# Both halves of the query projection in one step of the attention loop, and the output transposes two steps later

## The diff under test

The q projection, both halves, is done in step 2, and the rotation that reads it on DVE follows in step 2. The transposes of a_sb, and ACT's copy of them, go from step 1 to step 3, and from the upper to the lower half of misc. The layer-norm statistics on DVE go from step 2 to step 5. Waits are fitted to the new order.

```diff
@@ DVE body
-                    if p == 3 and there(n, c, 2):
+                    if p == 2 and there(n, c, 2):
                         rope_parts("q", n, c)
...
-                    if p == 2 and there(n, c, 3):
+                    if p == 5 and there(n, c, 3):
                         stats_of(n, 3)
@@ ACT body
                     if p == 1 and there(n, c, 0):
                         act.wait_ge(s["m_turned"], n + 1)
-                        if there(n, c, -2):
-                            act.wait_ge(s["a_turned"], n - 1)
...
-                    if p == 1 and there(n, c, -2):
+                    if p == 3 and there(n, c, -2):
                         act.wait_ge(s["a_turned"], n - 1)
                         wait_count(act, s["y_projected"], n - 2)
-                        nc.scalar.copy(a_t[:], misc[:, D:2 * D]).then_inc(s["a_taken"], 1)
+                        nc.scalar.copy(a_t[:], misc[:, 0:D]).then_inc(s["a_taken"], 1)
@@ PE body
-                        project("k", 0, 2, c_in[(c + 2) % RING][:])
-                        project("k", 1, 2, c_in[(c + 2) % RING][:])
-                    if p == 1 and (there(n, c, 0) or there(n, c, -2)):
+                        project("k", n, c, 2, c_in[(c + 2) % RING][:])
+                    if p == 1 and there(n, c, 0):
                         if there(n, c, 2):
                             pe.wait_ge(s["k_roped"], n + 3)
-                        if there(n, c, -2):
+                        else:
                             pe.wait_ge(s["o_normed"], 2 * (n - 1))
...
-                    if p == 1 and there(n, c, -2):
-                        for h in range(2):
-                            last = nc.tensor.transpose(misc[:, D + h * P:D + (h + 1) * P], a_sb[:, h, :, :], ident[:])
-                        last.then_inc(s["a_turned"], 1)
                     if p == 2 and there(n, c, 2):
...
-                        if there(n, c, -2):
-                            pe.wait_ge(s["a_taken"], n - 1)
                         pe.wait_ge(s["xn_ready"], n + 3)
-                        project("q", 0, 0, xn[:])
-                    if p == 3 and there(n, c, 2):
-                        project("q", 1, 0, xn[:])
+                        project("q", n, c, 0, xn[:])
+                    if p == 3 and there(n, c, -2):
+                        if there(n, c, 2):
+                            pe.wait_ge(s["q_roped"], n + 3)
+                        elif there(n, c, 0):
+                            pe.wait_ge(s["m_taken"], n + 1)
+                        pe.wait_ge(s["o_normed"], 2 * (n - 1))
+                        for h in range(2):
+                            last = nc.tensor.transpose(misc[:, h * P:(h + 1) * P], a_sb[:, h, :, :], ident[:])
+                        last.then_inc(s["a_turned"], 1)
```

More of the change, by code:

```diff
@@ L454, in _, with project @@
             pe.wait_ge(consts_in, 3 * 16)
[L456 to L459, removed]
+            def project(a, n, c, at, rhs):
+                for t in range(2):
+                    last = nc.tensor.matmul(misc[:, t * D:(t + 1) * D], w_in[:, at + t, :], rhs,
+                                            start=True, stop=True)
+                last.then_inc(s[a + "_projected"], 1)
             def scores(c, p):
@@ L538, in body @@
                         pe.wait_ge(c_loaded[(c + 2) % RING], 16 * uses(c, i, 2))
-                        project("k", 0, 2, c_in[(c + 2) % RING][:])
-                        project("k", 1, 2, c_in[(c + 2) % RING][:])
-                    if p == 1 and (there(n, c, 0) or there(n, c, -2)):
+                        project("k", n, c, 2, c_in[(c + 2) % RING][:])
+                    if p == 1 and there(n, c, 0):
                         if there(n, c, 2):
                             pe.wait_ge(s["k_roped"], n + 3)
-                        if there(n, c, -2):
+                        else:
                             pe.wait_ge(s["o_normed"], 2 * (n - 1))
-                    if p == 1 and there(n, c, 0):
                         pe.wait_ge(s["m_split"], n + 1)
@@ L558, in body @@
                             pe.wait_ge(s["k_roped"], n + 3)
+                        pe.wait_ge(s["xn_ready"], n + 3)
+                        project("q", n, c, 0, xn[:])
[8 more added lines that the diff above has]
+                        last.then_inc(s["a_turned"], 1)
+                    if p == 4 and there(n, c, -1):
                         if there(n, c, -2):
                             pe.wait_ge(s["a_taken"], n - 1)
-                        pe.wait_ge(s["xn_ready"], n + 3)
-                        project("q", 0, 0, xn[:])
-                    if p == 3 and there(n, c, 2):
-                        project("q", 1, 0, xn[:])
-                    if p == 4 and there(n, c, -1):
-                        if there(n, c, 2):
+                        else:
                             pe.wait_ge(s["q_roped"], n + 3)
-                        else:
-                            if there(n, c, 0):
-                                pe.wait_ge(s["m_taken"], n + 1)
-                            pe.wait_ge(s["a_taken"], n - 1)
                         pe.wait_ge(s["o_taken"], 2 * (n - 1) + 1)
```

## The computation

```python
x = x + jnp.tanh(g_xattn[0]) * _L0_xattn_ref(_layernorm(x, axis=-1), ctx_2048, Wq, bq, Wk, bk, Wv, bv, Wo, bo)
...
# inside _L0_xattn_ref: 8 heads of 8 channels, 256 positions
q = _rope(_proj(Wq, bq, x), 4); k = _rope(_proj(Wk, bk, c), 4); v = _proj(Wv, bv, c)
scores = jnp.einsum('bhqd,bhkd->bhqk', q, k) / jnp.sqrt(jnp.float32(kc))
p_attn = jax.nn.softmax(scores, axis=-1)
out = jnp.einsum('bhqk,bhkd->bhqd', p_attn, v)
return _proj(Wo, bo, out)
```

## The kernel as it stood

| what | value |
|---|---|
| median of 3 runs | 1514.77 us (1504.34 to 1518.22) |
| profiled execution, time | 1504.34 us |
| profiled execution, span | 1502.6 us |
| PE / DVE / ACT / POOL busy over the span | 91% / 61% / 50% / 41% |
| of the 60 us from 290 to 350: PE / DVE / ACT / POOL | 55.36 / 50.73 / 42.41 / 31.61 us |
| granted PE clock in that stretch | 1.00 |

### Profiler output for the unedited kernel

How to read it: one execution, slowest core, us unless ns; L and a number is a source line. 1 busy time by engine, 2 the same in 40 slices (tenths; PEclk the granted TensorE clock), 3 DMA queues, 4 the chain that set the end, 5 groups by cost and what they waited for, 6 DMA issues and landing times. The chain is left out here.

```text
span 1502.6 us, 31057 instructions
## 1 busy us (share of the span) xinstructions
PE 1363.1 (91%) x10098; PEld 1015.1 (68%) x10099; DVE 917.9 (61%) x1665; ACT 753.7 (50%) x1197; POOL 614.7 (41%) x722
## 2 busy tenths in 40 slices
PE   4898999999999759999898999999967799999998
PEld 2444444444444358888787888888865588888887
DVE  6788888888888248766654333333334566666653
ACT  0476767676777633323233333333324656666652
POOL 5455555454554017542556433200034344554320
PEclk9999999999999959999998999999975899999999
DMA  6121212121221023111564333211152011111000
GB/s 189 59 75 58 74 60 74 61 71 62 69 65 61 3 76 99 57 53 39 178 205 165 94 94 94 66 52 52 50 173 74 1 43 43 42 30 43 15 14 29
DMA packets 87983, 107.60 MB, mean 72 GB/s; under 512 B 10784, under 2 KB 78752, under 8 KB 87264
## 3 DMA queue, kind: packets, MB, share of 16 engines
q1 hardware_dynamic: 78160, 74.57, 15.5%
q0 software_dynamic: 9744, 31.99, 6.7%
HBM read 54.09 MB, written 25.03 MB: 53 GB/s over the span
## 5 line engine op out<-in xcount | busy, mean ns | idle before, releaser
L361 DVE TENSOR_REDUCE row_max<-s_ps 128x4 f32<-128x1024 f32 x256 | 312.4, 1222 | 61.7 <-PE s_ps L499 59.9
L417 ACT ACTIVATE e_t<-st_ps 128x1024 f32<-128x1024 f32 x256 | 262.3, 1025 | 139.8 <-PE st_ps L499 135.1
L499 PE MATMUL st_ps<-q_st,k_st 32*128 32x256 f32 x1024 | 129.9, 329 | 40.6 <-ACT e_t L417 17.2
L515 PE MATMUL o_ps<-e_t,v_st 128*32 128x256 f32 x2048 | 165.6, 395 | 0.0
L499 PEld LDWEIGHTS st_ps<-q_st,k_st 32*128 32x128 f32 x1024 | 79.4, 186 | 118.2 <-issue 73.8
L499 PE MATMUL s_ps<-k_st,q_st 32*128 32x256 f32 x1024 | 132.2, 340 | 9.1 <-DMA q_st<-q_part 7.9
L1654 POOL DMA_INDIRECT gathered_tail<-sorted_results,result_at x64 | 69.8, 1090 | 154.1 <-POOLq L2145 135.8
L1512 PE MATMUL y_ps_moe<-w_all_moe,xt_hi_moe 128*128 x568 | 113.0, 282 | 3.8 <-DVE xt_lo_moe L1331 3.8
L1891 DVE TENSOR_TENSOR h_all_tail<-silu_tail,u_ps_tail 128x512 f32<-128x512 f32 x64 | 43.8, 684 | 115.6 <-ACT silu_tail L1762 61.6
L1337 DVE TENSOR_TENSOR h_all_moe<-silu_moe,u_ps_moe 128x512 f32<-128x512 f32 x71 | 48.8, 687 | 106.9 <-PE u_ps_moe L1490 106.9
L1027 ACT COPY y_sb_moe<-y_ps_moe 128x256 f32<-128x256 f32 x71 | 26.5, 373 | 161.0 <-PE y_ps_moe L1512 161.0
(11 more groups left out here) (320 smaller groups left out, 3576.0 us busy)
## 6 DMA issues: line engine op xcount, KB each, us to landing
k_st<-k_part SPq DMA_DIRECT2D x96, 128.0 KB, 2.1
q_st<-q_part SPq DMA_DIRECT2D x96, 128.0 KB
stage_moe<-in_experts POOLq DMA_DIRECT2D x21, 512.0 KB, 4.2
rows_in_moe<-sorted_rows SPq DMA_DIRECT2D x71, 128.0 KB, 2.1
sorted_results<-y_sb_moe SPq DMA_DIRECT2D x71, 128.0 KB, 1.7
c_in<-in_ctx SPq DMA_DIRECT2D x32, 128.0 KB, 2.1
xn_moe<-in_ctx SPq DMA_DIRECT2D x8, 512.0 KB
context_tail<-in_ctx SPq DMA_DIRECT2D x8, 512.0 KB, 10.7
```

What stands on the lines that cost most here:

```text
L361: nc.vector.tensor_reduce(out, s_ps[p % 2][:], AX_X, ALU.max).then_inc(s["max_taken"], 1)
L417: nc.scalar.activation(e_t[t % 4][:], st_ps[:], ACT.Exp, scale=float(DH) ** -0.5)\
L499: last = nc.tensor.matmul(out, w, moving, start=True, stop=True)
L515: last = nc.tensor.matmul(o_ps[32 * j:32 * j + 32, u % 2, :], v_st[r][:, half_, u * UH + j, :], e_t[(2 * u + j // 2) % 4][:, j % 2, half_, :],
```

## On the chip

The edit cost 0.59% of the run time.

| | before | after |
|---|---|---|
| median, 20 runs each | 1508.07 us (1503.48 to 1518.84) | 1518.57 us (1511.91 to 1524.11) |
| ratio after to before | | 1.0059, 95% interval 1.0043 to 1.0077 |
| span of the profiled execution | 1502.6 us | 1521.6 us |
| PE / DVE / ACT / POOL busy over the span | 91 / 61 / 50 / 41% | 90 / 60 / 49 / 41% |

The kernel became slower by 0.59% by the ratio, which is 8.9 us of 1508.07 (6.5 to 11.6 by the interval).

A forecast was written before the change was run, and what follows sets the result against it. The prediction took attention steps to be bound by the PE-ACT loop over st_ps, or by PE under a whole projection. From a 1514.77 us median, 8 to 10 us more, rounded down a little, gave 1522 us, range 1510 to 1532.

The forecast's parts named there:

- its own sum: Attention stage: 0.27 to 0.32 us a tile times about 30 tiles, 8 to 10 us slower.
- A step is a loop between PE (the scores) and ACT (their exp) over one buffer: Attention steps: single-buffered st_ps makes scores and exp alternate, 1.80 us, in which PE fits a 0.70 us job.
- A whole projection of 1.13 us makes PE the limit: Step 2 with both q halves then looks like step 0: 2.07 in place of 1.80 us, plus 0.27.
- Nothing comes back in the steps that lose work: Steps 1 and 3 lose PE work that was hidden behind the exp loop, so they give nothing back.
- About 0.05 us more in step 3: Step 3 may pick up about 0.05 us, as step 1 does behind the long projection at 1.88 us.
- About 30 tiles with all work: Attention stage: the cost per tile, 0.27 to 0.32 us, counts about 30 times.
- The earlier q parts end no steady step: q parts reach DVE, POOL and the DMAs about 1.5 us earlier, but no steady step ends on those.
- Later stages are untouched: Stages after attention: the change leaves them as they are.
- The other side: DVE around the q rotation releases several steps' scores; spreading its work shortens a tile 0.3 us, about 1505 us in total.

## Review

### Why the prediction was right, and the size of its terms

The prediction was that the kernel gets slower by 8 to 10 us, because a step that had room for half a projection is given a whole one. It got slower by 8.9 us by the ratio of 1.0059 (the medians went from 1508.07 to 1518.57 us). The main cause is that one: joining the halves of the q projection makes PE the limit of step 2. With nothing but that edit in the kernel before, the time was 1518.22 us against 1509.19 us, ratio 1.006, and step 2 went from 1.797 to 2.067 us while no other step grew.

That the forecast time of 1522 us came within 3.4 us of the measured 1518.57 us is in part luck, since two errors offset each other. It started from 1514.77 us, the median of three executions, which is 6.7 us above the median of twenty. It then added only 7.2 us, less than the 8 to 10 us of its own sum, where the medians moved by 10.5 us.

- **A step is a loop between PE (the scores) and ACT (their exp) over one buffer, 1.80 us, whatever short job PE has in it.** Right for the tiles of the hardware loop. With the 0.70 us job of step 3 taken out altogether the step stayed at 1.80 us, and PE waited 0.72 us in its place. In the four tiles written out behind the loop such a step takes 1.71 us, so the 1.80 us is the length in the loop bodies and not that of the two engines' work alone; what adds the 0.09 us was not tried.
- **A whole projection of 1.13 us makes PE the limit, 2.07 us, by the look of step 0.** Right to the hundredth: 2.067 us. The move brought 0.43 us of PE work into a step that had 0.16 us of room, so it cost 0.27 us; with half of the projection left out of the changed kernel, the 0.43 us less gave those 0.27 us back (1.799 us). In the four tiles behind the loop the step grew by 0.36 us, from 1.70 us.
- **Nothing comes back in the steps that lose work.** Right for steps 1 and 3. Step 1 is 1.823 us after 1.822 us, without its transposes and the copy behind them; step 3 is 1.801 us after 1.805 us.
- **About 0.05 us more in step 3, as in step 1 behind the long projection.** Not there. It rested on one tile, in which step 1 took 1.88 us. In the mean step 1 takes 1.82 us, in the loop's rhythm of four tiles, and step 3 did not grow at all. The sum is 0.25 us a tile, under the 0.27 to 0.32 us forecast.
- **About 30 tiles with all work.** 29 by the code, so the mechanism gives 7.2 us; counted in the traces, 28 of them took 6.4 us more. 8.9 us was measured, with an interval from 6.5 to 11.6 us. What makes up the rest is not shown. The clock is a candidate that the prediction didn't name: where it stayed low while the last tiles drained, that part took 49.7 us in place of 43.4 us, and the mean granted clock was 0.948 over 37 executions of the changed kernel against 0.954 over 19 of before.
- **The earlier q parts end no steady step.** Right for nearly all steady tiles. In the trace before, PE waited twice in them for q's operand from the DMAs, 0.95 and 0.49 us; in the trace after it didn't. Missed was the fill of the pipeline: there PE waited 1.67 us for q's operand before and 0.55 us after, and the loop was reached 1.6 us earlier (67.3 against 68.9 us).
- **Later stages are untouched.** By the code they are. In the profiled executions the part behind attention took 975.1 us before and 983.0 us after; one trace of the kernel before doesn't show whether that belongs to the change.
- **The other side: DVE really releases several steps, and its spread work gains 0.3 us a tile.** It did not happen. With the statistics put back in step 2, where DVE has no gap from the q rotation through two reductions, the tile was 15.154 us against 15.155 us.

The profile says 91% busy for PE, and yet 0.70 us of PE work taken out of step 3 changed that step by 0.01 us. The Trainium skill, Perfetto Trace Analysis, section "Identifying the Most-Contended Engine", says that the busy share of matmuls is not a good measure of how close a kernel is to roofline. This case agrees, as far as a busy share of 91% went with room for 0.16 us more work in a step of 1.80 us.

### What to carry to other kernels

In a loop of steps that ping-pongs between two engines over one buffer, each step has a length set by that round trip, and filler work is free until it fills the gap: here about 0.86 us (0.70 us of it used, 0.16 us left). Filler is best spread so that no step goes over: half a job in a step without one cost 0.01 us, the same half on top of another cost 0.27 us, though the sum of the work is the same. Read the length of each step from the start of the same instruction in successive steps, averaged over many tiles, before the share of busy time and before the named releaser of a wait.

### What the runs showed of the hardware that wasn't expected

- The granted PE clock in the drain of attention (about 505 to 530 us) was 1.00 in the kernel with the joined halves and 0.52 in the changed kernel, in the same phase of work (189 against 151 matmul records in those 25 us). At 1.00 PE's busy time was 18.76 of 25 us, with waits of up to 0.64 us for an exp; the eight value products then take 0.64 us, and 1.08 us at the low level. The Trainium skill, TensorE: Matmul & The Clock Gate, section "What's actually happening", says that activity releases the throttle, and lists two states, 1.2 and 2.4 GHz. The two levels are seen here; why the same kind of work kept the high one in one execution and lost it in another is not shown by these runs.
- The hand-over from ACT back to PE is slower in the hardware loop than in the bodies written out behind it. In the loop the exp that began at 310.77 us and took 1.02 us was followed by scores at 312.03 us, a gap of 0.24 us. Behind the loop the gap is 430.98 - (429.81 + 1.02) = 0.15 us. Timelines of the kernel before, ACT and then PE:

```profile
429.81 1.02 ACT L417 ACTIVATE e_t<-st_ps 128x1024 f32<-128x1024 f32 x1 [1.05 <-PE st_ps L499]
```

```profile
430.98 0.38 PE L499 MATMUL st_ps<-q_st,k_st 32*128 32x256 f32 x2 [0.19 <-ACT e_t L417]
```

In the loop, the counts that a wait compares with depend by the code on the loop's counter; that this makes the 0.09 us was not tried.
- Tiles repeat with a period of four, 14.81 to 15.05 us before and 15.08 to 15.30 us after, although all four do the same work. The kernel uses rings of four buffers and loops over four bodies; which of the two makes the rhythm was not tried.
